# Layer 0's edge keys marked and filled inside the binary convolutions, sorted behind the norm

### What does this kernel compute?

```python
x = x + _L0_conv_ref(_ln_c(x), ...)      # binary convolutions
t = _to_tokens(x)
t = t + _L0_ffn_ref(_ln_t(t), ...)       # graph attention, then experts
...
# L0_conv
out = binarize(x)
o1 = bconv(out, w1, b1, 1)
...
out = prelu(jnp.concatenate([o1, o2, o3, o4], axis=1), a1)
out = prelu(bconv(binarize(out), wc, bc, 1), a2)
return out + x
...
# L0_ffn, x_flat: one row per token, 64 channels
h = (x_flat @ W_gat).reshape(M, HEADS, NUM_EXPERTS)
src = jnp.concatenate([edge_index[0], loops])
dst = jnp.concatenate([edge_index[1], loops])
a_src = (h * att_src).sum(-1)
a_dst = (h * att_dst).sum(-1)
e = jax.nn.leaky_relu(a_src[src] + a_dst[dst], negative_slope=0.2)
...
msg = h[src] * alpha[:, :, None]
agg = jax.ops.segment_sum(msg, dst, num_segments=M)
```

### What was edited?

The two edge lists are loaded at the start of the program and no longer after the convolutions. To have room beside the convolutions, layer 0's two key arrays get a place of their own in the arena (the source list lies in one of them), the destination list lies behind the first grid in BIG, whose clearing on GpSimd is split around it, and the two other arrays lie in T. The mark is cut into 12 stopping points (before: 8) and taken one piece at a time: one piece ahead of the first convolution's blocks and one after each block. The fill is taken one piece for each image of the second convolution, between the PReLU and the additions; what is left of it follows the last image. The two VectorE loops over images are unrolled for this. Then comes the norm, and the sort and split stand behind it. SyncE waits for `planned` before it loads the expert mix's small tables (they lie where keys lay) and before it copies the turned tokens to the upper 64 partitions.

```diff
+        first_keys = [carve(at + k * EC, EC) for k in range(2)]; at += 2 * EC
+        first_dst = BIG[:, B * W1G * W1G // 2:B * W1G * W1G // 2 + EC].bitcast(I32)
...
-        edges = [[idx_all, lo_all.bitcast(I32)], None]
-        key_homes = [(key[0], key[1], rank, hi_all), tuple(BIG[:, k * EC:(k + 1) * EC] for k in range(4))]
+        edges = [[first_keys[1].bitcast(I32), first_dst], None]
+        rank_homes = [T[:, 32 * k:32 * (k + 1), :].rearrange("q t c -> q (t c)") for k in range(2)]
+        key_homes = [(*first_keys, *rank_homes), tuple(BIG[:, k * EC:(k + 1) * EC] for k in range(4))]
...
-        def dve_conv0(dve, ch):
+        def dve_conv0(dve, ch, mark, fill):
...
-            dve.wait_ge(sem("pads_zero"), 3)
-            with dve.Fori(0, B) as b:
-                ch.enter(b, 4)
+            dve.wait_ge(sem("pads_zero"), 4)
+            next(mark)
+            for b in range(B):
                 for h in range(2):
...
                     dve.wait_ge(sem("grid2"), 4 * b + 2 * h + 2 + 4)
-            ch.leave(B)
-            with dve.Fori(0, B) as b:
-                ch.enter(b, 6)
+                    next(mark, None)
+            assert next(mark, "marked") == "marked"
+            for b in range(B):
                 for h in range(2):
                     dve.wait_ge(sem("conv2_out"), 2 * b + h + 1 + 2)
                     ch(nc.vector.tensor_scalar(z2[h][0:C], z1[h][0:C], 0.0, row("a2")[0:C], ALU.min, ALU.mult))
                     nc.vector.scalar_tensor_tensor(z2[h][0:C], z1[h][0:C], 0.0, z2[h][0:C], ALU.max, ALU.add).then_inc(sem("conv2_prelu"), 1)
+                next(fill)
                 for h in range(2):
...
-            ch.leave(B)
+            for _ in fill:
+                pass
             dve_stage_done()
...
-            nc.gpsimd.memset(BIG[:, :], 0.0).then_inc(sem("pads_zero"), 1)
+            nc.gpsimd.memset(BIG[:, 0:B * W1G * W1G // 2], 0.0).then_inc(sem("pads_zero"), 1)
+            nc.gpsimd.memset(BIG[:, B * W1G * W1G // 2 + EC:], 0.0).then_inc(sem("pads_zero"), 1)
...
         def sp_gat(sp, l):
             sp.wait_ge(sem("stage_done"), (1, 5)[l])
-            if l == 0:
-                sp_edges(sp, 0)
...
+            sp.wait_ge(sem("planned"), l + 1)
             sp_mix(sp, LAYER[l], NE)
             sp_twin(sp, l, (0, 3)[l])
...
             for j in range(SECTIONS):
                 ch(nc.vector.tensor_scalar(b, a, bits_of(KEY_ONE + (SECTIONS - 1 - j) * BUCKET_KEY), 0.0, ALU.is_ge, ALU.add, accum_out=cnt[:, j + 1:j + 2]))
-                if j % 4 == 3:
+                if j % 2:
                     yield
...
         def dve_gat(dve, ch, l):
             L = LAYER[l]
+            if l == 1:
+                dve_split_keys(dve, ch, 1)
+            dve_norm(dve, ch, X[:, :, :], Y[:, :, :], T[:, :, :], 1e-5)
+
             if l == 0:
-                for _ in dve_mark_keys(dve, ch, 0):
-                    pass
-                for _ in dve_fill_keys(dve, ch, 0):
-                    pass
                 for _ in dve_sort_keys(dve, 0):
                     pass
-            dve_split_keys(dve, ch, l)
-            dve_norm(dve, ch, X[:, :, :], Y[:, :, :], T[:, :, :], 1e-5)
+                dve_split_keys(dve, ch, 0)
```

More of the change, by code:

```diff
@@ L191, in program @@
         at = 0
-        key = [carve(at + k * EC, EC) for k in range(2)]; at += 2 * EC
-        rank = carve(at, EC); at += EC
+        at += 3 * EC
         WIDE = 2 * EC + 2 * PAIR
@@ L359, in dve_conv0 @@
                                     ALU.mult).then_inc(sem("w_signs"), 1)
-            dve.wait_ge(sem("pads_zero"), 3)
-            with dve.Fori(0, B) as b:
-                ch.enter(b, 4)
+            dve.wait_ge(sem("pads_zero"), 4)
+            next(mark)
+            for b in range(B):
+                image = slice(b, b + 1)
                 for h in range(2):
@@ L368, in dve_conv0 @@
                     zz = z2[h].rearrange("c (y x) -> c y x", x=WW)
-                    nc.vector.tensor_scalar(S2[0:C, bass.ds(b, 1), 1 + 16 * h:17 + 16 * h, 1:1 + WW].rearrange("c b y x -> c (b y) x"),
+                    nc.vector.tensor_scalar(S2[0:C, image, 1 + 16 * h:17 + 16 * h, 1:1 + WW].rearrange("c b y x -> c (b y) x"),
                                             zz[0:C], 0.0, 0.5, ALU.is_ge, ALU.subtract).then_inc(sem("grid2"), 1)
-                    nc.vector.tensor_scalar(S2[C:P, bass.ds(b, 1), 16 * h:16 + 16 * h, 1:1 + WW].rearrange("c b y x -> c (b y) x"),
+                    nc.vector.tensor_scalar(S2[C:P, image, 16 * h:16 + 16 * h, 1:1 + WW].rearrange("c b y x -> c (b y) x"),
                                             zz[C:P], 0.0, 0.5, ALU.is_ge, ALU.subtract).then_inc(sem("grid2"), 1)
                     dve.wait_ge(sem("grid2"), 4 * b + 2 * h + 2 + 4)
-            ch.leave(B)
-            with dve.Fori(0, B) as b:
-                ch.enter(b, 6)
+                    next(mark, None)
+            assert next(mark, "marked") == "marked"
+            for b in range(B):
                 for h in range(2):
@@ L381, in dve_conv0 @@
                     nc.vector.scalar_tensor_tensor(z2[h][0:C], z1[h][0:C], 0.0, z2[h][0:C], ALU.max, ALU.add).then_inc(sem("conv2_prelu"), 1)
+                next(fill)
                 for h in range(2):
-                    tiles = bass.ds(b * TB + h * TPB, TPB)
+                    tiles = slice(b * TB + h * TPB, b * TB + (h + 1) * TPB)
                     dve.wait_ge(sem("conv2_turned"), 2 * b + h + 1)
@@ L396, in act_conv0 @@
             act_std(act)
-            act.wait_ge(sem("pads_zero"), 1)
+            act.wait_ge(sem("pads_zero"), 2)
             for g in range(NB):
@@ L552, in dve_mark_keys @@
             ch(nc.vector.tensor_scalar(ai, dst, (N - 1) ^ (P - 1), HI_AT - LO_BITS, ALU.bitwise_and, ALU.logical_shift_left))
-            ch(nc.vector.tensor_scalar(bi, dst, P - 1, NODE_BITS, ALU.bitwise_and, ALU.logical_shift_left))
-            ch(nc.vector.tensor_tensor(ai, ai, bi, ALU.bitwise_or))
+            ch(nc.vector.tensor_scalar(ri, dst, P - 1, NODE_BITS, ALU.bitwise_and, ALU.logical_shift_left))
+            ch(nc.vector.tensor_tensor(ai, ai, ri, ALU.bitwise_or))
             ch(nc.vector.tensor_tensor(ai, ai, src, ALU.bitwise_or))
@@ L1637, in _ @@
                 sp.dma_start(to, A[name]).then_inc(sem("small_loaded"), 16)
+            sp_edges(sp, 0)
             sp_quads_zero(sp)
@@ L1669, in _ @@
             nc.vector.tensor_tensor(twice[:, :], ident[:, 0:C], ident[:, C:P], ALU.add).then_inc(sem("twice_ready"), 1)
-            dve_conv0(dve, ch)
+            dve_conv0(dve, ch, dve_mark_keys(dve, ch, 0), dve_fill_keys(dve, ch, 0))
             dve_gat(dve, ch, 0)
```

### Where does the old version spend its time?

The page is one execution under the profiler, slowest core; times in us unless marked ns, Lnnn a source line. Parts: engine busy times, 40 slices in busy tenths (PEclk is TensorE's granted clock), DMA queues, the critical chain, the costliest instruction groups (busy, mean ns, idle before and its releaser), DMA issues.

```text
span 5018.9 us, 67034 instructions
## 1 busy us (share of the span) xinstructions
PE 2634.5 (52%) x16461; PEld 1844.0 (37%) x16461; DVE 2918.4 (58%) x5917; ACT 1520.4 (30%) x3900; POOL 2225.4 (44%) x2161
## 2 busy tenths in 40 slices
PE   5500466666664835322222221466666664844898
PEld 2200455555553332122122221355555553334222
DVE  4599366666666353473566666366666666345444
ACT  1100255555553312000000000255555553410444
POOL 1000277777773000177888883277777773000000
PEclk9755555555555956655555555555555555965999
DMA  3000211111110010422222221211111110000000
GB/s 112 19 0 0 25 8 8 8 8 8 8 8 4 1 23 0 99 76 87 73 77 79 79 80 43 24 8 8 8 8 8 8 8 4 1 10 17 1 1 17
DMA packets 142659, 133.93 MB, mean 27 GB/s; under 512 B 86505, under 2 KB 122089, under 8 KB 141529
## 3 DMA queue, kind: packets, MB, share of 16 engines
q0 software_dynamic: 75776, 91.03, 9.9%
q1 hardware_dynamic: 66776, 41.58, 3.6%
HBM read 102.71 MB, written 21.36 MB: 25 GB/s over the span
## 4 chain that ended last, share of the span: by engine, by line
PE 43%; DVE 17%; POOL 15%; issue 10%; ACT 10%; SPq 1%; DMA 1%; DVEq 1%; POOLq 0%; ACTq 0%
PE ps L880 16%; POOL ARENA L1357 13%; PE ps L1143 4%; PE ps L864 4%; PE ps L1162 4%; PE ps L871 3%; ACT Y L814 2%; ACT T L814 2%; ACT T L819 2%; ACT Y L819 2%; POOL got_s L525 2%; PE ps L432 2%; DVE ARENA L639 2%; DVE ARENA L640 2%; PE ps L1148 1%
## 5 line engine op out<-in xcount | busy, mean ns | idle before, releaser
L525 POOL DMA_INDIRECT got_s<-tab_s,idx_s x1504 | 1421.9, 945 | 582.1 <-issue 479.3
L1357 POOL DMA_INDIRECT ARENA<-quads,idx_q x576 | 755.0, 1311 | 281.9 <-issue 268.8
L810 ACT ACTIVATE ARENA<-ARENA,lo_s 128x128 bf16<-128x128 f32 x1504 | 480.5, 390 | 35.3 <-ACT lo_s L806 0.7
L880 PE MATMUL ps<-T 128*128 128x160 f32 x1504 | 465.8, 491 | 6.1 <-DVE T L741 6.1
L880 PE MATMUL ps<-Y 128*128 128x160 f32 x1504 | 462.0, 488 | 3.2 <-DVE Y L741 3.2
L1083 DVE TENSOR_TENSOR ARENA<-ARENA,ps 128x512 f32<-128x512 f32 x390 | 250.5, 684 | 302.0 <-ACT ARENA L1111 302.0
L1507 PE MATMUL ps<-ident,ARENA 128*128 128x128 f32 x256 | 69.6, 428 | 673.9 <-DVE ARENA L1422 673.9
L880 PEld LDWEIGHTS ps<-T 128*128 128x128 f32 x1504 | 395.0, 330 | 6.5 <-issue 6.5
L880 PEld LDWEIGHTS ps<-Y 128*128 128x128 f32 x1504 | 391.9, 328 | 4.1 <-issue 3.8
L1418 DVE TENSOR_TENSOR ARENA<-ARENA 128x2304 f32<-128x2304 f32 x64 | 163.8, 2560 | 373.2 <-DMA ARENA<-quads,idx_q 373.2
L1111 ACT ACTIVATE ARENA<-ps,cols 128x512 f32<-128x512 f32 x390 | 247.0, 684 | 317.2 <-PE ps L1143 317.1
(11 more groups left out here) (393 smaller groups left out, 5472.6 us busy)
## 6 DMA issues: line engine op xcount, KB each, us to landing
got_s<-tab_s,idx_s POOLq DMA_INDIRECT x1504
quads<-zerob SPq DMA_DIRECT2D x1, 9344.0 KB, 31.5
ARENA<-quads,idx_q POOLq DMA_INDIRECT x576, 2.7
BIG<-BIG SPq DMA_DIRECT2D x4, 2048.0 KB, 12.4
quads<-Y SPq DMA_DIRECT2D x128, 64.0 KB, 1.7
X<-in_x_tok SPq DMA_DIRECT2D x1, 2048.0 KB, 8.1
ARENA<-in_L_src SPq DMA_DIRECT2D x2, 1024.0 KB, 5.0
ARENA<-in_L_dst SPq DMA_DIRECT2D x2, 1024.0 KB, 7.6
```

Source lines behind the costliest of these rows:

```text
L525: nc.gpsimd.indirect_dma_start(got_s[s][:, t, :], None, tab_s, bass.IndirectOffsetOnAxis(idx_s[s][:, t:t + 1].bitcast(U32), 0)).then_inc(s ...
L810: nc.scalar.activation(apart[:, t, :], iota_lo, ACT.Abs, bias=lo_s[s][:, t:t + 1], scale=-1.0).then_inc(sem(f"apart_ready{l}"), 1)
L880: mm = nc.tensor.matmul(ps[4 + q % 2][:, 0:HI * ROW_S], lo_hot[s][:, t, :], spread[s][:, t].rearrange("q i f -> q (i f)"), start=False, st ...
L1357: nc.gpsimd.indirect_dma_start(got_q[s][:, k, :, :].rearrange("q d c -> q (d c)"), None, quads, bass.IndirectOffsetOnAxis(idx_q[s][:, k:k ...
```

### How fast was the old version?

| what | value |
|---|---|
| median of 3 runs | 5018.78 us (5018.64 to 5024.31) |
| time of the profiled execution | 5020.66 us, span 5018.9 us |
| VectorE busy | 2918.4 us (58%) |
| TensorE matmul busy | 2634.5 us (52%) |
| GpSimd busy | 2225.4 us (44%) |
| ScalarE busy | 1520.4 us (30%) |
| mean granted TensorE clock | 0.598 of full speed |

### Faster or slower?

Change in run time: -2.6%.

| what | before | after |
|---|---|---|
| median | 5018.71 us (4 runs) | 4887.54 us (4 runs, 4882.17 to 4890.07) |
| ratio, 95% interval | | 0.9736 [0.9721, 0.9752] |
| span of the profiled execution | 5018.9 us | 4884.2 us |
| mean granted TensorE clock | 0.598 | 0.602 |

The kernel is 131.2 us faster, 2.6%. The predicted 4901 us lay 13.5 us above the measured median, and the range of 4884 to 4918 us holds it.

A forecast was written before the change was run, and what follows sets the result against it. Where the change acts, the kernel was taken as a serial chain of convolutions, VectorE alone, then TensorE alone. Terms of 116 + 38 - 36 = 118 us off the path gave 4901 us, range 4884 to 4918.

The forecast's parts named there:

- 116 us of load wait, mark and fill leave VectorE's solo stretch: Between convolutions and norm: the load wait and the mark and fill, 329.3 - 213.4 = 116 us, leave the path.
- some 12 us of fill stay behind: After the second convolution's last image: the rest of the fill, some 12 us, follows in the open.
- the marking, 56 us, hides in the first convolution for 1 to 3 us: First convolution, 16 blocks: nearly all of the about 56 us of marking hides, adding 1 to 3 us.
- 3.9 us a block: First convolution: VectorE's idle time, 63.2 us over 16 blocks, set against a marking piece of two counts, 4.6 us.
- half of the 41 us of fill inside the second convolution hides and 21 to 24 us lengthen it: Second convolution: of eight fill pieces, 41 us, about 20 hide and 21 to 24 lengthen the stage, then bound by VectorE.
- turn and projection, 38 us, fit under the sort: Layer 0: TensorE's turn and projection, 556.1 - 518.4 = 38 us, fit under the sort of about 158 us beside them.
- VectorE's index set-up covers the later copy of the turned tokens: Before the edge loop: the copy goes out just ahead of the node table, and index set-up on VectorE should cover it.
- layer 2 stays as it is: After layer 0's start: the edge loop itself and layer 2 should stay as they are, with no gain or loss.
- TensorE's granted clock stays in the edge loops and in this stage: Edge loop and layer 2: TensorE's granted clock should stay as it is.
- The sum up to layer 0's first gather: Start to edge loop: 116 + 38 - 36 = 118 us off the path, the loop starting at about 438 us instead of 556.

### Why was the prediction right, and where it missed?

The main cause of the 131 us: VectorE worked alone for 109 us on marking and filling the edge keys while TensorE idled, and TensorE turned and projected for 38 us while VectorE idled. The change laid both under work that was there anyway. With marking and filling put back behind the convolutions the kernel took 4960.9 us, 73 us more than the changed kernel's 4887.5; with the sort put back ahead of the norm it took 4923.1 us, 36 us more. A third part, 8 us by the time (4895.8 us with it undone) and 9 us in the trace, is a gain in layer 2 that was not forecast. The three make 117 of the 131 us. The 7.3 us that VectorE no longer waits for the edge lists are read from the traces; no run put that load back.

Point by point:

- That 116 us of load wait, mark and fill leave VectorE's solo stretch, and some 12 us of fill stay behind: right. The wait of 7.3 us is gone and the solo stretch fell from 108.6 to 11.9 us.
- That the marking, 56 us, hides in the first convolution for 1 to 3 us: right, the stage grew from 92.3 to 94.2 us. The way there was not quite the forecast's. It took VectorE's idle time as 3.9 us a block, an average into which the one wait of 13.7 us ahead of the first block goes; the other gaps were 3.3 us, so each of the eight pieces of two counts, 4.6 us, overran its gap, by 1.3 us. That this cost TensorE only two waits of 1.6 us together comes from the buffers between the engines and from the last four blocks, which carry no piece. With the fill already behind the second convolution, putting the marking there too cost 56.8 us.
- That half of the 41 us of fill inside the second convolution hides and 21 to 24 us lengthen it: right. The stage grew from 57.4 to 77.9 us, 20.5 more, and VectorE was busy for 70.7 of the 77.9; without the pieces it took 56.2 us, and the kernel 4904.1 us, 16.6 more. TensorE's granted clock also fell, from 0.81 to 0.71, but it waited for VectorE in that stage, so the clock did not set its length. A stage whose helper engine has 3 us to spare an image and is given 5 becomes bound by that engine, and pays the difference only. The Trainium skill (Perfetto Trace Analysis, Optimization Strategy) states that a kernel whose most contended engine changes over time may gain by interleaving such stretches, and both stages agree: the first took in 51 us more VectorE work (32.45 to 83.77 us busy) for 1.9 us, the second 39 us (31.47 to 70.71) for 20.5 us.
- That turn and projection, 38 us, fit under the sort: right. They cost nothing in the open, and the sort's 66 passes took 155.6 us beside them and 155.8 us alone.
- That VectorE's index set-up covers the later copy of the turned tokens: right but for 3.3 us. The node table landed 16.5 us after its issue instead of 12.8, yet the chain never waits for it: it runs through VectorE's reads of the bucket plan (its sequencer, until about 470 us). Six of the first reads took about 1 us each where three did before, and the later ones 0.3 in both. The 3.3 us come with the new order: with the sort ahead of the norm again, where the copy goes out long before the table, three reads were long and the stretch took 33.7 us instead of 36.4. The long reads fall where transfers are in flight, but so do some of the short ones; that the transfers slow them was not tested.
- That layer 2 stays as it is: wrong, and this is the step that failed. The forecast put it at nothing. The marking's stops were made finer for layer 0, but layer 2 uses the same function between the tiles of its deformable convolution, so it is not true either that only layer 0 was touched. There a piece of four counts (9.3 us) with the tile's own VectorE work made a step of 14.4 to 15.4 us against 12.9 us that GpSimd's gathers need; a piece of two (4.7 us) fits. Eight steps of 12.9 us replaced four of 14.9 and four of about 13.2, which is 9.3 us. The stretch around it shortened by 9.5 us, and with layer 2's pieces of four alone put back it was 1110.1 us long again. That TensorE's granted clock stays in the edge loops and in this stretch was right: 0.50 to 0.51 before and after.

The sum up to layer 0's first gather was forecast as 118 us and measured as 118.2. Unforecast are layer 2's 9.5 us and another 7.0 us, which lie in parts where the change leaves the work of the compute engines as it was: 4.1 us between layer 0's first gather and the deformable convolution (1529.4 to 1525.3 us) and 2.9 us behind the start of layer 2's edge loop (1789.5 to 1786.6). The traces of the four kernels with a part undone have 1525.7 to 1528.6 and 1784.1 to 1787.2 us there, so all five traces with the change lie under the one of the kernel before. The edge loops are not in this gain: from their first to their last round they took 973.3 and 979.1 us before, 973.9 and 979.8 after. Executions of the kernel before spread over 9 us (5014.05 to 5023.31), so this rest may be a difference between executions; no run isolated it, and its cause is open.

### What carries over to other kernels?

Size a piece of foreign work by the idle time of its engine at each step, not by the stage's average, and ask what lies between that engine and the one that sets the pace. In the first convolution 4.6 us pieces went into 3.3 us gaps and were nearly free, because buffers took up the lag and the last blocks gave it back. In the second, 4.8 us pieces went into gaps of some 2.6 us an image, each image's transposes waited for VectorE, and the pieces cost half their length. When a shared generator's stopping points change, price every caller: the second caller here gained 9.5 us that the forecast had as zero. To see which engine paces an interleaved loop, look at whether its instruction behind each piece starts with no idle time, and then whether the other engine waits: in the first convolution VectorE had no idle time ahead of fourteen blocks, yet TensorE waited only 1.6 us for it.

### What did the runs show of the hardware that was not expected?

At the start VectorE stands still behind GpSimd's clearing. Its first cast, of 128x128 values, took 16.8 us in the kernel before and 15.4 in the changed one. GpSimd's timeline before (start us, length us):

```profile
12.01 7.79 POOL L461 MEMSET BIG<- 128x9248 f32 x1
19.75 7.79 POOL L462 MEMSET ARENA<- 128x9248 bf16 x1
27.50 1.79 POOL L463 MEMSET W<- 128x2048 f32 x1
```

and VectorE's:

```profile
12.56 16.82 DVE L1668 CAST identb<-ident 128x128 bf16<-128x128 f32 x1 [12.56 <-DMA cols<-in_cols]
```

The cast ended at 29.38 us, 0.1 us after the last of three back-to-back clearings (29.29), and not between two of them. In the changed kernel the clearings ended at 28.30 and the cast at 28.39. The four other kernels show the same, the cast ending 0.1 us after the last clearing. The Trainium skill (SBUF — State Buffer, Who interferes with whom) states that a VectorE instruction in a two-port mode, which a cast can enter, and a GpSimd instruction contend for a shared port pair: whoever issues first has it for its whole instruction, and the other blocks fully. On the block the trace agrees, if this cast ran in such a mode, which the trace does not show: it came 0.5 us after the first clearing had started. But it was also held through the second and the third clearing, which started 7 and 15 us after it. That clearing holds VectorE up is thus read from when both end and was not isolated by a run. It would explain why the convolutions started 1.0 us earlier in the changed kernel: splitting the clearing around the destination list leaves 7,200 instead of 9,248 values a partition, and the clearing's later start (12.69 instead of 12.01) took part of it back.
